# A layer norm's normalising step on ScalarE with scale and shift columns, and new instruction orders

## What was changed

The two VectorE operations a pair that computed (sum - mean) * rstd go away. VectorE instead computes a small column, shift = -mean * rstd, for both graphs at once, and ScalarE computes sum * rstd + shift, one activation a graph. In the lists `xn1` moves from VectorE's to ScalarE's, and `shift1` takes a place in VectorE's.

```diff
 @block.scalar
+            def normal_rows1(pair):
+                ready(act, s["shift1"], pair)
+                read_out(act, s["scaled1"], pair, "gam1")
+                for g in range(G):
+                    last = act.activation(at(gam1, pair)[:, g, :], at(sum1, pair)[:, g, :], ACT.Identity,
+                                          bias=at(shift1, pair)[:, g:g + 1], scale=at(rstd1, pair)[:, g:g + 1])
+                last.then_inc(s["normal1"], 1)
...
 @block.vector
-            def normal_rows1(pair):
+            def shift_columns1(pair):
                 ready(dve, s["rstd1"], pair)
-                read_out(dve, s["scaled1"], pair, "gam1")
-                for g in range(G):
-                    last = dve.tensor_scalar(at(gam1, pair)[:, g, :], at(sum1, pair)[:, g, :], at(mean1, pair)[:, g, 0:1],
-                                             at(rstd1, pair)[:, g:g + 1], ALU.subtract, ALU.mult)
-                last.then_inc(s["normal1"], 1)
+                read_out(dve, s["normal1"], pair, "small")
+                dve.scalar_tensor_tensor(out=at(shift1, pair), in0=at(mean1, pair)[:, :, 0], scalar=-1.0, in1=at(rstd1, pair),
+                                         op0=ALU.mult, op1=ALU.mult).then_inc(s["shift1"], 1)
```

All five lists and nearly all of `BANKS` are new as well. Apart from `xn1` and `shift1` each list holds the same steps in another order. The loads and the first lines of TensorE's list:

```diff
 SYNC_ORDER = """
-table:0 w0:0 xt:1 xt:2 adj:0 adj:1 wk1:0 x:0 wq1:0 xt:3 xt:4 x:1 adj:2 w1c:0 w2k:0 adj:3 x:2 w2v:0 w2q:0 rows1:0
-rows2:0 x:3 w3:0 xt:5 x:4 xt:6 xt:7 adj:4 y:0 adj:5 adj:6 x:5 y:1 x:6 x:7 adj:7 y:2 y:3 y:4 y:5 y:6 y:7 y:8
+table:0 w0:0 xt:1 adj:0 adj:1 wq1:0 wk1:0 xt:2 w1c:0 x:0 xt:3 x:1 xt:4 w2k:0 adj:2 w2q:0 adj:3 w2v:0 x:2 rows2:0 xt:5
+rows1:0 xt:6 x:3 w3:0 x:4 adj:4 adj:5 x:5 xt:7 x:6 x:7 y:0 adj:6 y:1 adj:7 y:2 y:3 y:4 y:5 y:6 y:7 y:8
 """
...
 TENSOR_ORDER = """
-warm:0 sp0:0 cst:0 p0:0 p0b:0 sr0:0 kb0:0 p0:1 p0:2 kb0:1 pt0:0 cst1:0 pv0:0 comb:0 pt0:1 xt1:0 kb0:2 p0:3 pv0:1 tt1:0
-xt1:1 xc1:0 s1:0 pt0:2 kb0:3 tt1:1 pt1:0 xc1:1 pv1:0 s1:1 pt0:3 pv0:2 p0:4 pt1:1 xt1:2 pv0:3 pv1:1 tt1:2 xt2:0 sp3:0
+warm:0 sp0:0 p0:0 cst:0 p0b:0 sr0:0 kb0:0 p0:1 cst1:0 kb0:1 pt0:0 comb:0 pv0:0 pt0:1 p0:2 xt1:0 pv0:1 kb0:2 p0:3 tt1:0
+xt1:1 xc1:0 s1:0 kb0:3 pt0:2 xc1:1 pt1:0 tt1:1 pv1:0 pv0:2 s1:1 sp3:0 xt1:2 pt0:3 p0:4 pt1:1 tt1:2 pv1:1 xc1:2 xt2:0
...
```

More of the change, by code:

```diff
@@ L86 @@
-pt2_1:8 pt2_0:8 pt3:5 pv2:7 xt3:6 pt2_2:8 pt2_3:8 ot2:7 pv3:5 pv2:8 p3:6 ot2:8 kb3:6 xt3:7 xt3:8 p3:7 p3:8 kb3:7 pt3:6
+warm:0 sp0:0 p0:0 cst:0 p0b:0 sr0:0 kb0:0 p0:1 cst1:0 kb0:1 pt0:0 comb:0 pv0:0 pt0:1 p0:2 xt1:0 pv0:1 kb0:2 p0:3 tt1:0
+xt1:1 xc1:0 s1:0 kb0:3 pt0:2 xc1:1 pt1:0 tt1:1 pv1:0 pv0:2 s1:1 sp3:0 xt1:2 pt0:3 p0:4 pt1:1 tt1:2 pv1:1 xc1:2 xt2:0
+pv0:3 s1:2 qt2:0 kt2:0 pt1:2 v2:0 xt1:3 cb2:0 sc:0 xt2:1 pv1:2 tt1:3 xc1:3 v2:1 qt2:1 kt2:1 s1:3 cb2:1 pt2_1:0 pt2_2:0
+pt2_0:0 pt2_3:0 xt2:2 sc:1 pv2:0 pt1:3 v2:2 ot2:0 kt2:2 cb2:2 pv1:3 xt3:0 pt2_1:1 qt2:2 p3:0 pt2_3:1 kb0:4 kb3:0 p0:5
@@ new lines @@
+pt2_0:1 pt2_2:1 sc:2 pv2:1 pt3:0 pt0:4 xt2:3 kb0:5 ot2:1 pv0:4 pv3:0 v2:3 xt3:1 pt2_0:2 xt1:4 qt2:3 pt2_3:2 p3:1 kt2:3
+kb3:1 pt2_2:2 cb2:3 pt2_1:2 tt1:4 sc:3 pv2:2 pt0:5 xc1:4 ot2:2 pt3:1 pv0:5 s1:4 p0:6 xt3:2 pt2_3:3 xt1:5 pt2_2:3 pv3:1
+p3:2 kb0:6 pt2_0:3 kb3:2 xc1:5 pt1:4 pt2_1:3 tt1:5 pv1:4 pv2:3 pt0:6 s1:5 ot2:3 pv0:6 p0:7 pt3:2 pt1:5 xt3:3 xt1:6
+pv1:5 pv3:2 p3:3 xc1:6 xt2:4 kb3:3 tt1:6 kb0:7 v2:4 kt2:4 pt0:7 s1:6 pv0:7 qt2:4 xt2:5 xt1:7 cb2:4 pt1:6 sc:4 pv1:6
+tt1:7 kt2:5 xc1:7 pt2_2:4 s1:7 pt3:3 v2:5 qt2:5 cb2:5 pt2_3:4 pt2_0:4 pt2_1:4 sc:5 xt2:6 pt1:7 pv2:4 pv1:7 pt2_0:5
@@ L87 @@
+qt2:6 v2:6 ot2:4 pt2_1:5 cb2:6 kt2:6 pt2_3:5 pv3:3 xt3:4 sc:6 pt2_2:5 xt2:7 p3:4 pv2:5 v2:7 ot2:5 qt2:7 kb3:4 kt2:7
+cb2:7 pt2_3:6 xt3:5 sc:7 pt2_0:6 pt2_2:6 pt2_1:6 p3:5 pt3:4 kb3:5 pv2:6 pv3:4 ot2:6 pt2_2:7 pt2_1:7 pt2_0:7 pt2_0:8
+pt2_2:8 pt2_3:7 pt2_1:8 pt2_3:8 pt3:5 xt3:6 pv2:7 pv3:5 ot2:7 pv2:8 p3:6 ot2:8 xt3:7 kb3:6 xt3:8 p3:7 p3:8 pt3:6 kb3:7
 kb3:8 pv3:6 pt3:7 pt3:8 pv3:7 pv3:8
@@ L90 @@
 SCALAR_ORDER = """
[L91 to L104, removed]
+w0hi:0 sr0c:0 log:0 exp0:0 pt0c:0 hi0:2 exp0:1 mhi:0 hi0:3 pt0c:1 hi1:0 hi0:4 chi:0 whi1:0 log:1 tt1c:0 hi1:1 exp0:2
+xc1c:0 pt0c:2 exp1:0 pt1c:0 xc1c:1 exp0:3 tt1c:1 whi0:0 hi0:5 hi1:2 exp1:1 xn1:0 pt1c:1 tt1c:2 pt0c:3 whi2:0 hi2:0
@@ new lines @@
+xc1c:2 whi3:0 hi0:6 exp1:2 xn1:1 qt2c:0 pt1c:2 kt2c:0 hi1:3 log:2 hi2:1 exp2_1:0 exp2_2:0 exp2_0:0 tt1c:3 xc1c:3 xn1:2
+exp2_3:0 kt2c:1 qt2c:1 pt2_1c:0 pt2_2c:0 pt2_0c:0 pt2_3c:0 hi2:2 exp1:3 pt1c:3 ot2c:0 exp2_1:1 log:3 exp2_0:1 kt2c:2
+hi3:0 exp2_3:1 pt2_1c:1 qt2c:2 exp2_2:1 pt2_3c:1 xn1:3 pt2_0c:1 pt2_2c:1 exp3:0 exp0:4 ot2c:1 pt0c:4 pt3c:0 hi2:3
+exp2_0:2 exp2_1:2 exp2_3:2 hi3:1 hi1:4 exp2_2:2 pt2_3c:2 pt2_0c:2 hi0:7 qt2c:3 log:4 kt2c:3 pt2_1c:2 pt2_2c:2 tt1c:4
+exp0:5 exp3:1 ot2c:2 pt0c:5 log:5 exp2_3:3 xc1c:4 exp2_2:3 exp1:4 hi3:2 pt3c:1 exp2_0:3 hi1:5 pt2_2c:3 exp2_1:3
@@ new lines @@
+pt2_3c:3 pt2_0c:3 pt2_1c:3 pt1c:4 xc1c:5 exp0:6 tt1c:5 ot2c:3 pt0c:6 exp3:2 exp1:5 xn1:4 pt1c:5 hi3:3 pt3c:2 hi1:6
+hi2:4 xn1:5 xc1c:6 tt1c:6 exp0:7 pt0c:7 kt2c:4 exp3:3 exp1:6 qt2c:4 hi2:5 hi1:7 pt1c:6 exp2_2:4 tt1c:7 exp2_1:4
+exp2_3:4 kt2c:5 xc1c:7 pt2_2c:4 exp2_0:4 xn1:6 pt3c:3 exp1:7 qt2c:5 pt2_3c:4 pt2_0c:4 log:6 pt2_1c:4 hi2:6 pt1c:7
+exp2_0:5 exp2_1:5 ot2c:4 pt2_0c:5 qt2c:6 exp2_2:5 exp2_3:5 log:7 xn1:7 pt2_1c:5 kt2c:6 pt2_3c:5 hi3:4 hi2:7 pt2_2c:5
+exp2_2:6 exp2_1:6 ot2c:5 exp2_0:6 exp2_3:6 qt2c:7 kt2c:7 hi3:5 pt2_3c:6 exp3:4 pt2_0c:6 pt2_2c:6 exp2_2:7 exp2_3:7
@@ L105 @@
+pt2_1c:6 pt3c:4 exp2_1:7 exp2_1:8 exp2_0:7 ot2c:6 exp2_0:8 exp2_2:8 pt2_2c:7 exp3:5 exp2_3:8 pt2_3c:7 pt2_2c:8 pt3c:5
+hi3:6 ot2c:7 pt2_3c:8 ot2c:8 hi3:7 hi3:8 exp3:6 pt3c:6 exp3:7 exp3:8 pt3c:7 pt3c:8
 """
 VECTOR_ORDER = """
-ones:0 prods:0 cols0:0 consts:0 w0lo:0 qk0:0 p0c:0 z0:0 max0:0 qk0:1 bkcol:0 p0c:1 z0:1 consts2:0 max0:1 qk0:2 rinv0:0
-x1:0 cols1:0 p0c:2 mlo:0 rinv0:1 lo1:0 z0:2 x1:1 clo:0 max0:2 qk0:3 rinv0:2 row1:0 lo1:1 zm1:0 z0:3 p0c:3 rinv1:0
-max0:3 row1:1 sum1:0 stats1:0 zm1:1 rinv0:3 mean1:0 x1:2 xn1:0 rinv1:1 qk0:4 lo1:2 sum1:1 p0c:4 stats1:1 mean1:1 lo2:0
@@ L111 @@
[L111 to L124, removed]
+ones:0 prods:0 cols0:0 consts:0 qk0:0 bkcol:0 consts2:0 z0:0 max0:0 p0c:0 qk0:1 w0lo:0 z0:1 rinv0:0 max0:1 p0c:1
@@ new lines @@
+rinv0:1 x1:0 cols1:0 mlo:0 qk0:2 p0c:2 lo1:0 clo:0 x1:1 qk0:3 p0c:3 z0:2 max0:2 row1:0 lo1:1 zm1:0 z0:3 max0:3 rinv1:0
+row1:1 rinv0:2 sum1:0 x1:2 stats1:0 zm1:1 mean1:0 lo1:2 shift1:0 rinv1:1 qk0:4 p0c:4 cols3:0 sum1:1 stats1:1 row1:2
+lo2:0 mean1:1 rinv0:3 x1:3 zm1:2 shift1:1 rinv1:2 ac2:0 v2c:0 bias2:0 lo1:3 sc1:0 sc2:0 lo2:1 sum1:2 sc0:0 stats1:2
+row1:3 mean1:2 sc3:0 ac2:1 shift1:2 v2c:1 rinv2:0 bias2:1 zm1:3 lo2:2 sc1:1 sc0:1 sc3:1 o2:0 ac2:2 rinv1:3 v2c:2
+bias2:2 sum1:3 lo3:0 stats1:3 sc2:1 mean1:3 qk3:0 p3c:0 shift1:3 z3:0 z0:4 qk0:5 max3:0 max0:4 p0c:5 sc0:2 rinv0:4
@@ new lines @@
+sc1:2 rinv2:1 rinv3:0 o2:1 lo2:3 x1:4 sc3:2 y:0 ac2:3 v2c:3 sc2:2 lo3:1 rinv2:2 lo1:4 qk3:1 p3c:1 z3:1 bias2:3 z0:5
+max0:5 max3:1 rinv0:5 sc2:3 sc3:3 sc0:3 row1:4 o2:2 x1:5 zm1:4 sc1:3 qk0:6 p0c:6 lo3:2 rinv3:1 y:1 lo1:5 qk3:2 z3:2
+p3c:2 rinv2:3 max3:2 z0:6 row1:5 max0:6 rinv1:4 sum1:4 stats1:4 mean1:4 zm1:5 o2:3 rinv0:6 x1:6 shift1:4 qk0:7 p0c:7
+rinv1:5 lo3:3 rinv3:2 sum1:5 lo1:6 y:2 stats1:5 qk3:3 p3c:3 mean1:5 z3:3 lo2:4 shift1:5 row1:6 z0:7 max0:7 rinv0:7
+max3:3 zm1:6 ac2:4 x1:7 v2c:4 bias2:4 lo2:5 rinv3:3 lo1:7 sc2:4 sc3:4 sc1:4 rinv1:6 sc0:4 sum1:6 row1:7 stats1:6
@@ new lines @@
+mean1:6 shift1:6 zm1:7 sm2_1:4 ac2:5 v2c:5 sm2_3:4 bias2:5 sm2_0:4 sm2_2:4 rinv1:7 rinv2:4 sc0:5 sc1:5 lo2:6 sc2:5
+sum1:7 sc3:5 stats1:7 sm2_0:5 ac2:6 mean1:7 o2:4 bias2:6 shift1:7 sm2_2:5 v2c:6 sm2_1:5 sm2_3:5 y:3 lo3:4 rinv2:5
+sc2:6 sc1:6 lo2:7 qk3:4 sc0:6 sc3:6 sm2_1:6 sm2_2:6 ac2:7 o2:5 v2c:7 sm2_0:6 sm2_3:6 p3c:4 z3:4 bias2:7 max3:4 lo3:5
+rinv2:6 sc2:7 sc3:7 rinv3:4 sc1:7 sc3:8 sc1:8 sc2:8 qk3:5 sc0:7 sm2_3:7 z3:5 sc0:8 max3:5 sm2_0:7 y:4 o2:6 pt2_0c:7
+pt2_1c:7 p3c:5 pt2_1c:8 sm2_3:8 pt2_0c:8 rinv3:5 sm2_1:7 sm2_2:7 sm2_1:8 lo3:6 rinv2:7 y:5 o2:7 sm2_2:8 sm2_0:8
@@ L125 @@
+rinv2:8 qk3:6 o2:8 z3:6 lo3:7 max3:6 lo3:8 p3c:6 qk3:7 qk3:8 z3:7 z3:8 max3:7 max3:8 rinv3:6 p3c:7 p3c:8 rinv3:7
+rinv3:8 y:6 y:7 y:8
 """
 GPSIMD_ORDER = """
-neg0:0 lo0:2 neg0:1 fills:0 neg1:0 neg1:1 lo0:3 neg0:2 full1:0 neg0:3 mrow1:0 full1:1 scale2q:0 lo0:4 mrow1:1 wlo2:0
-neg1:2 rstd1:0 gmul1:0 x2:0 wlo1:0 wlo0:0 lo0:5 rstd1:1 mrow1:2 full1:2 gmul1:1 x2:1 lo0:6 full1:3 neg1:3 wlo3:0
-mrow1:3 rstd1:2 gmul1:2 x2:2 x3:0 rstd1:3 gmul1:3 x2:3 neg0:4 x3:1 neg0:5 lo0:7 neg1:4 full1:4 neg1:5 mrow1:4 x3:2
@@ L131 @@
-neg1:6 full1:5 neg0:6 rstd1:4 gmul1:4 mrow1:5 x3:3 x2:4 neg0:7 neg1:7 full1:6 rstd1:5 mrow1:6 gmul1:5 x2:5 mrow1:7
-full1:7 rstd1:6 gmul1:6 x2:6 rstd1:7 x3:4 gmul1:7 x2:7 x3:5 x3:6 x3:7 x3:8
+neg0:0 fills:0 neg0:1 neg1:0 neg1:1 lo0:2 lo0:3 full1:0 neg0:2 wlo1:0 scale2q:0 mrow1:0 neg0:3 lo0:4 full1:1 neg1:2
+mrow1:1 wlo0:0 rstd1:0 gmul1:0 x2:0 full1:2 mrow1:2 wlo2:0 rstd1:1 gmul1:1 x2:1 full1:3 rstd1:2 neg1:3 mrow1:3 gmul1:2
+x2:2 neg1:4 lo0:5 wlo3:0 x3:0 rstd1:3 neg0:4 gmul1:3 x2:3 x3:1 full1:4 neg0:5 lo0:6 mrow1:4 x3:2 neg0:6 full1:5 lo0:7
@@ L133 @@
```

(17 more changed lines are left out.)

## The program it belongs to

```python
x = L0(x, adj)                      # single-head graph attention, leaky logits, masked softmax, + feats
# layer 1
scores = (x @ Wq + bq) @ (x @ Wk + bk).T / 16
attn = where(mask, 0, softmax(where(mask, -1e18, scores)))
x = x + (attn @ x) @ Wc
mu = mean(x, -1); var = mean((x - mu) ** 2, -1)
x = (x - mu) * rsqrt(var + 1e-5) * gamma + beta
x = L2(x, adj)                      # eight heads of 32, log-adjacency bias, softmax, + x
x = L3(x, adj)                      # as L0
```

## Baseline

| | before |
|---|---|
| median of 3 executions | 190.86 us |
| profiled execution, its own time | 191.25 us |
| span of its slowest core (core 4) | 189.5 us |
| spans of the 8 cores | 187.1 to 189.5 us |
| TensorE (PE) matmuls | busy 181.7 us, 96% of the span, 1746 instructions |
| VectorE (DVE) | 157.4 us, 83%, 675 |
| ScalarE (ACT) | 139.1 us, 73%, 458 |
| GpSimd (POOL) | 78.7 us, 42%, 90 |

### One profiled run, no edit

The page is one execution under the profiler, slowest core; times in us unless marked ns, Lnnn a source line. Parts: engine busy times, 40 slices in busy tenths (PEclk is TensorE's granted clock), DMA queues, the critical chain, the costliest instruction groups (busy, mean ns, idle before and its releaser), DMA issues. The chain is left out here.

```text
span 189.5 us, 5674 instructions; the slowest of 8 cores (187.1 to 189.5 us)
## 1 busy us (share of the span) xinstructions
PE 181.7 (96%) x1746; PEld 168.1 (89%) x1746; DVE 157.4 (83%) x675; ACT 139.1 (73%) x458; POOL 78.7 (42%) x90
## 2 busy tenths in 40 slices
PE   7999999999999999999899999999999999999882
PEld 7989999899998998999799999999988999987661
DVE  1477789888967989967788868987999999999984
ACT  2238479356999999996999763556989989799241
POOL 0074477798952261205552560852350540102300
PEclk9999999999999999999999999999999999999998
DMA  6967995200000000020253001000000001002103
GB/s 143 216 180 203 224 200 190 55 0 3 3 0 9 24 5 0 3 79 4 37 150 96 3 0 55 5 0 5 0 5 0 0 3 61 2 0 61 55 0 111
DMA packets 10332, 10.39 MB, mean 55 GB/s; under 512 B 704, under 2 KB 9024, under 8 KB 10304
## 3 DMA queue, kind: packets, MB, share of 16 engines
q1 hardware_dynamic: 10160, 9.78, 20.1%
q10 hardware_dynamic: 144, 0.26, 0.4%
HBM read 7.94 MB, written 2.10 MB: 53 GB/s over the span
## 5 line engine op out<-in xcount | busy, mean ns | idle before, releaser
L789 ACT ACTIVATE te_sb<-te_sb,nmax 128x128 f32<-128x128 f32 x128 | 45.2, 399 | 1.7 <-DVE nmax L1089 1.6
L1089 DVE CUSTOM_DVE_ANT_0 te_sb<-ps,pair_bias_sb 128x128 f32<-128x128 f32 x128 | 28.7, 285 | 1.4 <-PE ps L600 1.2
L733 ACT ACTIVATE e_sb<-leaky_sb,nmax 128x128 f32<-128x128 f32 x48 | 18.8, 395 | 8.8 <-DVE nmax L993 4.6
L1263 POOL TENSOR_TENSOR x<-o_sb,x 128x512 f32<-128x512 f32 (+1 forms) x9 | 10.5, 1166 | 34.2 <-DVE o_sb L1144 30.2
L719 ACT ACTIVATE xhi<-ps 128x512 fp32r<-128x512 f32 (+1 forms) x25 | 14.5, 581 | 8.9 <-PE ps L507 8.9
L611 PE MATMUL ps<-table,te_sb 128*128 128x128 f32 x128 | 18.2, 274 | 0.2 <-DVE o_sb L1144 0.2
L767 ACT ACTIVATE ptm_sb<-ps 128x512 f32<-128x512 f32 (+1 forms) x32 | 16.9, 568 | 1.7 <-PE ps L611 1.6
L921 DVE TENSOR_TENSOR xlo<-ps,xhi 128x512 fp32r<-128x512 f32 (+1 forms) x25 | 16.6, 663 | 1.8 <-ACT xhi L719 1.5
L576 PE MATMUL ps<-fp_sb,pt_sb 128*128 128x256 f32 x64 | 16.4, 387 | 0.3 <-ACT pt_sb L743 0.3
L507 PE MATMUL ps<-table,x 128*128 128x128 f32 x96 | 14.9, 276 | 0.9 <-POOL x L1263 0.8
L611 PEld LDWEIGHTS ps<-table,te_sb 128*128 128x128 f32 x128 | 14.5, 141 | 1.3 <-issue 0.7
(11 more groups left out here) (136 smaller groups left out, 558.5 us busy)
## 6 DMA issues: line engine op xcount, KB each, us to landing
x<-in_x SPq DMA_DIRECT2D x8, 256.0 KB, 6.4
xt<-in_x_turned SPq DMA_DIRECT2D x7, 256.0 KB, 5.8
out<-y SPq DMA_DIRECT2D x7, 256.0 KB, 2.4
adj<-in_adj SPq DMA_DIRECT2D x8, 128.0 KB, 5.2
rows<-in_later_rows SPq DMA_DIRECT2D x2, 256.0 KB, 10.2
xt<-in_x_turned ACTq DMA_DIRECT2D x1, 256.0 KB, 3.2
w<-in_fc_w_t SPq DMA_DIRECT2D x1, 256.0 KB, 4.1
te_sb<-in_Wk_t SPq DMA_DIRECT2D x1, 256.0 KB, 9.0
```

Source lines behind the costliest of these rows:

```text
L733: last = act.activation(at(e[n], pair)[:, g, :], at(lk[n], pair)[:, g, :], ACT.Exp, scale=scale, bias=at(nmax[n], pair)[:, g:g + 1], accum ...
L789: last = act.activation(at(te2, pair)[:, j, c, g, :], at(te2, pair)[:, j, c, g, :], ACT.Exp, scale=-1.0, bias=at(nmax2, pair)[:, j, c, g:g ...
L1089: last = dve.tensor_tensor_reduce(at(te2, pair)[:, j, c, g, :], bank_of(f"sc{j}", whole(pair))[:, (c * G + g) * P:(c * G + g + 1) * P], at ...
```

## Timing with the edit

Slower: a run takes 1.9% more time than it did.

| | before | changed |
|---|---|---|
| median of 4 executions | 190.76 us | 194.61 us |
| ratio to before | | 1.0194, 95% interval 1.0138 to 1.0251 |
| spans of the 8 cores in the profiled execution | 187.1 to 189.5 us | 191.5 to 192.2 us |

The change made the kernel 3.8 us slower, 1.9%. One execution in four of each kernel, at 214 us, ran with some cores at a lower granted clock; the medians count it, the ratio leaves it out.

What follows compares the result with a forecast made beforehand. TensorE was taken as the bound, busy 181.7 of 189.5 us; its work 0, middle gaps at best minus 2 us, start and tail plus or minus 1 us, taken as minus 0.5 us, gave 190.3 us, range 187.8 to 193.3 us.

Steps and rivals of the forecast that it cites:

- start and tail plus or minus 1 us by the new orders: At the kernel's start and end, the new instruction orders were to shift the time by at most 1 us either way.
- The sum: Whole kernel: TensorE's work 0, middle gaps at best minus 2 us, start and tail plus or minus 1 us; taken as minus 0.5.
- Neither sets the pace while TensorE has no gap: Stretches from 60 and 140 us: load moves between nearly full VectorE and ScalarE, neither limiting while TensorE has no gap.
- ScalarE's activation as 0.37 us: On ScalarE, 16 added activations of 128x256 at about 0.37 us each, 6.0 us in all.
- 6 us less: On VectorE, 16 operations removed, 6.5 us, and 8 tiny ones added under 0.1 us each: about 6 us net.
- 4.7 us in the last ten: TensorE's open time in the last ten us, where the last pair's chain runs out, out of 7.8 us open.
- 18.89 + 1.5 us wanted in the stretch from 60 us: ScalarE's work wanted in the stretch from 60 us with the added activations, making it the pacemaker there.
- The mechanism named for the other side: Full stretches: exponentials queue behind ScalarE's new activations, about 1 us lost in each of four, 195 us; over 2% slower: 0.10.
- TensorE's own work: Whole kernel: the change gives TensorE no less to do, counted as 0.
- the longer chain: GpSimd's wait for normalised rows, 7.5 us over seven pairs, gets one hop longer, but TensorE has other work meanwhile.

## Looking back

### Why the prediction failed

The prediction was 190.3 us with a range of 187.8 to 193.3 us; the kernel took 194.61 us, 1.0194 times as long as before (interval 1.0138 to 1.0251). The change is not the small gain that was forecast but a clear loss, just inside 2%, and its interval reaches beyond.

**The main cause of the slowdown is the new instruction lists and banks: they alone cost as much as the whole change.** With them and the step still on VectorE the kernel took 195.33 us, 4.5 us over the kernel before. With the move to ScalarE as well it took 194.61 us, so on top of them the move adds nothing that can be measured. The move isn't free by itself: with the old lists and banks it made the kernel take 195.71 us, 4.9 us over. Either half is enough, the losses don't add up, and neither half alone, taken away, gives time back. That the changed kernel loses its time to the lists rather than to ScalarE is read from the places: its TensorE falls behind where it does with the new lists alone (1.4 against 2.4 us between 71 and 80 us, 1.1 against 1.3 us between 149 and 157 us), and with all but 2 of the 256 columns of ScalarE's normalising activation left out it still took 193.65 us, no clear difference.

The lists' loss sits in both halves: a kernel with the new lists up to 95 us and the old ones behind lost 2.4 us between 71 and 80 us, 1.8 us at the seam, and nothing from 97 us on; the mirror image lost 2.4 us at the seam and then 3.1 us from 105 to 176 us, as the full new lists do. Which orders or banks among them cost what is open. One stall was found and removed (0.77 us in which VectorE stood for a mask whose slot had only just come free); the kernel then took 195.20 us, no faster, and a fall of 1.0 us had opened between 114 and 122 us.

**The step that failed: "start and tail plus or minus 1 us by the new orders".** The sum gave the new orders 1 us at most, at the ends, and no price in the middle. The runs showed 4.5 us for them alone, nearly all of it in the middle: 2.4 us between 71 and 80 us and 3.1 us between 105 and 176 us, with some of it won back between. The rows could not give a price, but they could have told that a price was due: from 140 to 160 us TensorE was busy for 20.00, VectorE for 19.43 and ScalarE for 18.61 of 20 us. That such a stretch has more orders that are worse than better is my argument; no run counts them.

**"Neither sets the pace while TensorE has no gap" was wrong too.** It was said of VectorE and ScalarE, to count the moved load at nothing. Sixteen idle activations, put on ScalarE in the kernel before, for which nobody waited, made it 4.6 us slower (195.41 us). In the stretch from 60 us, where TensorE had shown no idle time in the kernel before, 1.1 us appeared, and from 140 us 2.3 us. Eight of them in the full stretches cost 3.3 us (194.21 us), the other eight 0.7 us (191.63 us). TensorE's busy share is no sign of who sets the pace: ScalarE at 18.9 of 20 us was a limit just as well. The Trainium skill says (Perfetto Trace Analysis, "Tensor Engine Instruction (MATMUL, LD_WEIGHTS)") that "the TE profiler **estimates** the end time from instruction size + SBUF delay". The changed kernel agrees with this in that TensorE's busy time is not a measure of its work alone: it showed 0.8 us more of it (182.5 against 181.7 us) for the same 1746 matmuls.

**Sizes.** I took ScalarE's activation as 0.37 us, from a copy of the same shape. It took 0.60 us: 8.8 us of busy time for the 16 and not 6.0 us. By luck this did little harm to the load as counted: neighbouring activations overlap by about 0.1 us at their ends, and ScalarE's busy time as a whole grew by 6.2 us (139.1 to 145.3 us). The right row was in the trace of before: the logarithm, also 128x256, also out of SBUF and with a bias column, took 0.516 us. The Trainium skill (ScalarE: Activation LUTs, "What ACT_TABLE_LOAD costs") gives 186 ns + 0.833 ns a column with constant scale and bias, and about 93 ns more for each of the two that is a column: by that page, as an estimate, 585 ns with scale and bias columns; the trace's 585 to 635 ns agree. On VectorE I counted on 6 us less and got 2.3 us: the eight shift columns, estimated at under 0.1 us each, took 0.16 us each undisturbed and 2.5 us in all on core 0, and the new lists made VectorE's other operations longer (159.2 against 157.4 us with the lists alone and the same operations), several of them beside GpSimd (below). Two readings of the prediction were off as well, and neither made the miss. "4.7 us in the last ten" counts the half microsecond from the span's end at 189.5 to 190 us, so the start and the tail leave 2.5 us for the middle and not 2 us. "18.89 + 1.5 us wanted in the stretch from 60 us" counts four activations; two lie in that stretch, 1.1 us in the changed kernel.

**The mechanism named for the other side** was that ScalarE becomes the pacemaker, at 195 us. It is real in the old lists: with the move and the old lists the kernel took 195.71 us. In the changed kernel it adds nothing that can be measured, since the new lists are as slow without the move.

**What was right:** TensorE's own work stayed the same. That the longer chain costs little fits too, but is not shown by itself: in the old lists the move cost 4.9 us where ScalarE's load without the chain cost 4.6 us, and the move also relieves VectorE, so the 0.3 us between them is the chain's cost less what that relief gave back.

### What to carry to other kernels

In hand-placed lists for five engines, a list that fits is worth more than most single operations: here new lists and banks alone cost 4.5 us, a seam between two sets of lists 1.8 and 2.4 us, and the kernel that looked relieved of 6 us of VectorE work got slower. Price a moved operation by the engine that receives it, stretch by stretch: 8 activations cost 3.3 us where ScalarE had next to no gaps, and 0.7 us where it had some. Try the new order without the move and the move without the new order; here the two losses didn't add up, and either run alone would have told half of it. When neither half alone gives time back, compare where the engines fall behind, not only the totals.

### What the runs showed of the hardware

VectorE operations that read only SBUF can stand still while GpSimd works. The shift column, two elements a partition, normally took 0.16 us. In the changed kernel on core 0 VectorE's and GpSimd's lines read

```profile
151.20 0.94 DVE L1083 SCALAR_TENSOR_TENSOR shift_sb<-mean_sb,rstd_sb 128x2 f32<-128x2 f32 x1
```
```profile
150.83 1.29 POOL L1270 TENSOR_TENSOR x<-o_sb,x 128x512 f32<-128x512 f32 x1
```

GpSimd's operation ended at 152.12 us, the column at 152.14 us. Behind it ScalarE and TensorE waited in turn:

```profile
152.17 1.10 ACT L777 ACTIVATE gam_sb<-sum_sb,shift_sb,rstd_sb 128x256 f32<-128x256 f32 x2 [0.52 <-DVE shift_sb L1083]
153.17 0.58 ACT L768 ACTIVATE ptm_sb<-ps 128x512 f32<-128x512 f32 x1
153.65 0.82 ACT L759 ACTIVATE kt_sb<-ps,table 128x256 f32<-128x256 f32 x2
```
```profile
154.62 1.17 PE L601 MATMUL ps<-kt_sb,qt_sb 32*128 32x128 f32 x32 [0.87 <-ACT kt_sb L759]
```

The lines of one tile, before and then changed, on core 0, show the same: the operation with one PSUM and one SBUF tensor (L976, then L985) keeps its length, the one with two SBUF reads (L988, then L997) reaches 1.04 us in place of 0.65 us.

```profile
L976 DVE SCALAR_TENSOR_TENSOR leaky_sb<-ps,qk_sb,neg_sb x32: 259/343/351, 10.6 to 182.3; 128x128 f32<-128x128 f32 x32
L988 DVE SCALAR_TENSOR_TENSOR leaky_sb<-leaky_sb x17: 292/415/645, 11.3 to 182.7; 128x256 f32<-128x256 f32 x15, 128x128 f32<-128x128 f32 x2
```
```profile
L985 DVE SCALAR_TENSOR_TENSOR leaky_sb<-ps,qk_sb,neg_sb x32: 340/344/352, 10.1 to 185.4; 128x128 f32<-128x128 f32 x32
L997 DVE SCALAR_TENSOR_TENSOR leaky_sb<-leaky_sb x17: 282/424/1041, 10.8 to 186.2; 128x256 f32<-128x256 f32 x15, 128x128 f32<-128x128 f32 x2
```

On core 0 of the changed kernel seven VectorE operations that read only SBUF, and take 0.15 to 0.7 us when left alone, lasted over 0.75 us beside a GpSimd operation; in the kernel before it was two. Those two, and one of the seven, read one SBUF tensor each: a 128x2 tensor-scalar operation took 1.02 us in place of 0.2 us, and a normalising one of 128x256 took 1.19 us in place of 0.41 us. The Trainium skill (SBUF — State Buffer, "SBUF: two separate sides") calls the port pair that VectorE and GpSimd share "an **exclusive lock**, not a bandwidth split"; by that page VectorE takes it for an operation in a two-port mode, or for one with two SBUF inputs against a GpSimd operation that reads SBUF. The traces agree beside tensor-tensor operations of GpSimd: where such a one had run for over 0.5 us already, the 128x256 operation of L997 ended 0.28 to 0.30 us after it (six times on core 0), and where it began 0.26 us behind the VectorE operation, that one took its usual 0.42 us. Beside GpSimd's masks they agree only in part: a shift column at 53.86 us took 0.38 us and was over while the mask ran on for 0.7 us. In which mode the operations with one input ran, no run here shows.

How much of the new lists' loss comes from such collisions is not shown. Summed over core 0 and against each operation's usual length, the stretching took 2.8 us in the kernel before, 5.3 us in the changed kernel and 5.1 us with the new lists alone. But it took 6.0 us with the activation cut to 2 columns, and that kernel was no slower than the changed one (193.65 us). So the sum doesn't set the time; what counts is whether somebody waits behind the stretched operation, as behind the column above.
